# Adding the carried state on TensorE instead of VectorE, in a state-space layer with a mixture of experts

## What was changed

`tail_T` first multiplies the old state `xi` with the identity into the whole of `RR` (`start=True`), and then adds the four turned blocks of the contribution to it, as matrix products with the identity in place of transposes. `state` reads this sum in `RR` for its two products. VectorE's own sum, `state_sum`, and its place in the lists are gone. At a group's end the experts need the bank `RR`, so for the group's last tile ScalarE copies the sum to `zz` (`group_state`), and `state` reads that. `tail` now waits until the products with the transition have read `RR` (`x_done`).

```diff
@@ -70,7 +70,7 @@
 
 
 PRODUCTS, COPIES, SUMS, NORMS, NORMS_C, TAIL, TAIL_T, OUT = 1, 2, 0, 2, 4, 4, 6, 7
-MASK, UBAR, GATES, TILE_OUT, STATE_SUM, STATE = 2, 3, 5, 6, 7, 3
+MASK, UBAR, GATES, TILE_OUT, STATE = 2, 3, 5, 6, 3
 MID_STEPS = KP + OUT + 1
 
 A_STATS, A_XN, A_XNT = KP - 2, KP - 1, KP
@@ -532,6 +532,8 @@
                 n = u * NX + e
                 h = hh_of(u, n)
 
+                if whole(u) and e == 0:
+                    pe.wait_ge(z_done, u + 1)
                 if e >= 2:
                     pe.wait_ge(acc, acc_before(u, e - 1))
                 elif u == EARLY:
@@ -609,7 +611,7 @@
                 pe.wait_ge(ub_done, tile + 1)
                 pe.wait_ge(vt_done, min(NH * (tile + 1), TURNED))
                 if tile:
-                    pe.wait_ge(z_done, tile)
+                    pe.wait_ge(x_done, tile)
 
                     pe.wait_ge(acc, GT * NX * (tile // GT))
                 u = ub[tile % 2]
@@ -641,9 +643,11 @@
             def tail_T(tile):
 
                 pe.wait_ge(rts_done, tile + 1)
+                pe.matmul(RR[:], ident[:], xi[tile % 2][:].rearrange("p i d -> p (i d)"), start=True, stop=False)
                 for i in range(2):
                     for j in range(2):
-                        last = pe.transpose(RR[:, i * DI + j * 128:i * DI + (j + 1) * 128], rts[:, j, i, :], ident[:])
+                        last = pe.matmul(RR[:, i * DI + j * 128:i * DI + (j + 1) * 128], rts[:, j, i, :], ident[:],
+                                         start=False, stop=(i == 1 and j == 1))
                 last.then_inc(rt_done, 1)
 
             def op(tile):
@@ -882,6 +886,12 @@
                 act.activation(rts[:], RR[:].rearrange("p (j i n) -> p j i n", j=2, i=2), ACT.Copy)\
                     .then_inc(rts_done, 1)
 
+            def group_state(g):
+                act.wait_ge(rt_done, GT * (g + 1))
+                if g:
+                    act.wait_ge(x_done, GT * g)
+                act.activation(zz[:], RR[:].rearrange("p (i d) -> p i d", i=2), ACT.Copy).then_inc(z_done, 1)
+
             def norm2(u):
                 hb = h_read("xnT2", u)
                 g, c0, c1 = UNITS[u]
@@ -965,6 +975,7 @@
                         if k == F_DEN:
                             running_den(g + 1)
                 if g + 1 < NG:
+                    group_state(g)
                     front_late(g + 1, "u", 1)
                     front_late(g + 1, "z", 1)
                     norm2(g)
@@ -1229,23 +1240,20 @@
                 dve.tensor_tensor(m[:, 2:4], view(y, 0, (3 * TS, 2), (0, 2), (1, TS)),
                                   view(pr, W0 + o + 1, (0, 2), (SL, 2), (1, TS)), ALU.mult).then_inc(mul_done, 1)
 
-            def state_sum(tile):
-                dve.wait_ge(rt_done, tile + 1)
-
-                if tile:
-                    dve.wait_ge(xi_done, tile + 1)
-                dve.tensor_tensor(zz[:], xi[tile % 2][:], RR[:].rearrange("p (i d) -> p i d", i=2), ALU.add)\
-                    .then_inc(z_done, 1)
-
             def state(tile):
 
                 k = NH * (tile % GT)
                 dve.wait_ge(tr_done, tile // GT + 1)
-                dve.wait_ge(z_done, tile)
+                if tile % GT:
+                    dve.wait_ge(rt_done, tile)
+                    s = RR
+                else:
+                    dve.wait_ge(z_done, tile // GT)
+                    s = zz
                 pick = lambda col: view(tr, col * 2 * KP + k, (KP, 2), (1, NH), (0, HD))
                 full = lambda t: t[:].rearrange("p i (h d) -> p i h d", h=NH)
-                dve.tensor_tensor(full(x1), pick(0), view(zz, 0, (0, 2), (HD, NH), (1, HD)), ALU.mult)
-                dve.tensor_tensor(full(x2), pick(1), view(zz, DI, (0, 2), (HD, NH), (1, HD)), ALU.mult)\
+                dve.tensor_tensor(full(x1), pick(0), view(s, 0, (0, 2), (HD, NH), (1, HD)), ALU.mult)
+                dve.tensor_tensor(full(x2), pick(1), view(s, DI, (0, 2), (HD, NH), (1, HD)), ALU.mult)\
                     .then_inc(x_done, 1)
                 dve.wait_ge(x_done, tile)
                 dve.tensor_tensor(xi[tile % 2][:], x1[:], x2[:], ALU.add).then_inc(xi_done, 1)
@@ -1393,9 +1401,6 @@
                         fill_part(fill_op, mm, i0, n, part)
                 dve.wait_ge(fill, FILL_OPS * (g + 1))
                 for k in range(STEPS_OF[g]):
-                    for tile in due(g, k, STATE_SUM):
-                        if tile % GT < GT - 1:
-                            state_sum(tile)
                     if k < KP:
                         pair(KP * g + k)
                     for tile in due(g, k, OUT):
@@ -1425,7 +1430,6 @@
                     dve.wait_ge(x2_done, GT * (g + 1))
                     norm_stats(LN2, g)
 
-                    state_sum(GT * (g + 1) - 1)
                     matrices(g + 1, 0)
                     norm_apply(LN2, g)
                     matrices(g + 1, 1)
@@ -1433,7 +1437,6 @@
                     matrices(g + 1, 2)
             causal_g(NT * NH - 1)
             tile_out(END - 1)
-            state_sum(END - 1)
             router_max(EARLY)
             state(END)
             residual(END - 1)
```

## The program it belongs to

```python
def step(carry, inp):                      # one time step, 2048 of them, 4 heads
    y, v = carry                           # each 64 x 128 a head
    denom = 1.0 + dt * kdamp + dt ** 2 * A
    v = (v - dt * A * y + dt * u_t * Bv_t) / denom
    y = y + dt * v + dt * u_t * By_t
    o = einsum(y, Cy_t) + einsum(v, Cv_t)
    return (y, v), o

x = x + attention(layernorm(x))            # projections, convolution, the scan above, output projection
x = x + experts(layernorm(x))              # router, one shared and eight routed experts, 256 wide
```

## Baseline

| what | value |
|---|---|
| time, median of 3 runs | 568.67 us (568.64 to 570.19) |
| the profiled execution's own time | 575.02 us |
| its span | 573.3 us |
| TensorE (PE) busy | 436.3 us, 76% |
| VectorE (DVE) busy | 486.8 us, 85% |
| ScalarE (ACT) busy | 273.2 us, 48% |
| GpSimd (POOL) busy | 208.6 us, 36% |
| chain that ended last | PE 25%, DVE 24%, POOL 11%, issue 7%, ACT 2% |

### One profiled run, no edit

How to read it: one execution, slowest core, us unless ns; L and a number is a source line. 1 busy time by engine, 2 the same in 40 slices (tenths; PEclk the granted TensorE clock), 3 DMA queues, 4 the chain that set the end, 5 groups by cost and what they waited for, 6 DMA issues and landing times.

```text
span 573.3 us, 9315 instructions
## 1 busy us (share of the span) xinstructions
PE 436.3 (76%) x3220; PEld 354.0 (62%) x3220; DVE 486.8 (85%) x1206; ACT 273.2 (48%) x454; POOL 208.6 (36%) x269
## 2 busy tenths in 40 slices
PE   2933007998889937898789964989689974998997
PEld 1822006886756726786675744778575754787886
DVE  5389998989889998969989998979989998878642
ACT  1641232555656633436626633546546633443563
POOL 2021005667630006647740005756750004677200
PEclk9968557999999978979998986989998985999999
DMA  6400000000000010000000000000000000000000
GB/s 220 139 1 1 0 0 1 2 3 1 1 1 0 2 37 1 2 1 0 3 1 1 0 20 0 2 2 1 1 1 1 1 16 3 3 1 1 2 9 11
DMA packets 8433, 7.05 MB, mean 12 GB/s; under 512 B 1593, under 2 KB 7618, under 8 KB 8258
## 3 DMA queue, kind: packets, MB, share of 16 engines
q1 hardware_dynamic: 8386, 6.46, 3.7%
HBM read 5.41 MB, written 1.05 MB: 11 GB/s over the span
## 4 chain that ended last, share of the span: by engine, by line
PE 25%; DVE 24%; POOL 11%; issue 7%; ACT 2%; DVEq 0%; POOLq 0%; ACTq 0%
PE HB L516 4%; DVE tp L1112 3%; POOL vt L1506 3%; DVE xr L1329 3%; POOL big L1503 3%; PE HB L524 3%; PE RR L544 2%; DVE mm L1229 2%; PE OO L544 2%; DVE mm L1191 2%; DVE hist L1112 2%; POOL rinv L1523 2%; PE BC L562 2%; DVE pr L1191 2%; PE GV L544 1%
## 5 line engine op out<-in xcount | busy, mean ns | idle before, releaser
L1503 POOL TENSOR_TENSOR big<-mm 128x256 f32<-128x256 f32 x64 | 48.9, 763 | 263.0 <-DVE mm L1229 263.0
L562 PE MATMUL BC<-xnT,winT 128*128 128x128 f32 x512 | 77.0, 298 | 79.0 <-DVE mm L1229 78.8
L562 PEld LDWEIGHTS BC<-xnT,winT 128*128 128x128 f32 x512 | 68.5, 208 | 84.8 <-DVE mm L1229 81.3
L1506 POOL TENSOR_TENSOR vt<-mm 128x256 f32<-128x256 f32 x64 | 58.9, 921 | 0.0
L832 ACT ACTIVATE pr<-hist 128x512 f32<-128x512 f32 x32 | 34.0, 1115 | 51.3 <-DVE hist L1112 51.3
L516 PE MATMUL HB<-xnT,w 128*128 128x512 f32 x108 | 55.3, 641 | 2.2 <-ACT gtm L917 1.2
L584 PE MATMUL GV<-big,vt 128*128 128x128 f32 x256 | 45.1, 302 | 11.3 <-POOL vt L1506 11.3
L1112 DVE TENSOR_TENSOR tp<-big,hist 128x256 f32<-128x256 f32 x124 | 52.0, 420 | 1.4
L854 ACT ACTIVATE big<-GV 128x256 f32<-128x256 f32 x60 | 23.0, 384 | 61.7 <-PE GV L587 60.8
L1227 DVE TENSOR_TENSOR mm<-BC,pr 128x512 f32<-128x512 f32 x64 | 44.1, 688 | 4.9
L584 PEld LDWEIGHTS GV<-big,vt 128*128 128x128 f32 x256 | 36.6, 206 | 18.0 <-POOL vt L1506 15.5
(11 more groups left out here) (190 smaller groups left out, 1075.8 us busy)
## 6 DMA issues: line engine op xcount, KB each, us to landing
xr<-in_x SPq DMA_DIRECT2D x4, 256.0 KB, 4.9
winT<-in_w_inT SPq DMA_DIRECT2D x1, 1024.0 KB, 6.6
w<-in_rw SPq DMA_DIRECT2D x1, 1024.0 KB
out<-xr SPq DMA_DIRECT2D x3, 256.0 KB, 2.3
taps<-in_dw_wT SPq DMA_DIRECT2D x1, 512.0 KB, 4.1
w<-in_sw SPq DMA_DIRECT2D x2, 128.0 KB
out<-xr SPq DMA_DIRECT2D x2, 128.0 KB, 1.8
winT<-in_w_inT SPq DMA_DIRECT2D x1, 130.0 KB, 2.8
```

The source lines that it names most:

```text
L562: last = pe.matmul(b[:, j * TS:(j + 1) * TS], winT[:, col:col + NS], xt, start=True, stop=True)
L1503: pool.tensor_tensor(wt[q % 8][:], m[:, 0], m[:, 3], ALU.add)
L1506: pool.tensor_tensor(vt[q % 2][:], view(m, 5 * TS, (-3 * TS, 2), (1, TS)), view(m, 3 * TS, (TS, 2), (1, TS)), ALU.subtract).then_inc(wv_do ...
```

## Forecast, written ahead of the run

It took TensorE and VectorE as almost equally loaded, TensorE with least room. Plus 11.5 us in nine tiles and 1 us in six, minus 5.4 us for products and about 2 us slack, made 5 us slower: 573.5 us, between 565 and 580.

## Measured

Run time went up by 2.0%.

| what | before | after |
|---|---|---|
| time, median of all runs | 569.52 us (568.64 to 570.81, 10 runs) | 580.54 us (578.85 to 584.14, 10 runs) |
| ratio to the kernel before, 95% interval | | 1.020 (1.0172 to 1.0227) |
| the profiled execution's own time, its span | 575.02, 573.3 us | 579.07, 577.4 us |
| TensorE busy | 436.3 us | 447.8 us |
| VectorE busy | 486.8 us | 467.1 us |

The changed kernel is slower by 2.0%, 11 us.

What follows compares the result with a forecast made beforehand.

Steps and rivals of the forecast that it cites:

- TensorE's list gets 1.3 us longer in each of 15 tiles: Turned blocks plus identity product, ahead of the output projection: about 1.9 us instead of 0.60, 19 us in all.
- the nine tiles where VectorE waits at the residual: Nine tiles of 16 whose residual waits for the output projection: 1.3 us each lands on the path, 11.5 us.
- the other six: Remaining tiles: VectorE's saved 0.68 us and TensorE's added 1.3 us nearly even out, 1 us more.
- Minus 5.4 us for the products that read PSUM: VectorE's products with the transition in twelve tiles read PSUM, saving about 0.45 us each.
- slack swallows about 2 us: Allowance over the whole kernel: about 2 us of the added time disappears in slack.
- The strongest way to the other side: VectorE mostly sets the pace; half its 15.6 us saving counts, near 562 us; 22% for faster by over 0.3%.

## Review

### Why the prediction was wrong

Forecast were 573.5 us, between 565 and 580, which is 4.8 us over the 568.67 us known then; measured were 580.54, 11.0 us over the kernel before. The direction was right, the size was less than half of what came.

- **That TensorE's list gets 1.3 us longer in each of 15 tiles.** Right. The wide product and the turn as eight instructions take 1.31 us more than four transposes, 19.7 us in all. That they are enough for the whole loss is shown: with only TensorE's part made, and VectorE's sum kept at its size, the kernel took 585.43 us, 15.4 us over the kernel before. The main cause of the measured outcome is this work on an engine that was busy 15.56 of 15.56 us in the second tile, and 16.86 of 16.86 us after.
- **That it lands on the path only in the nine tiles where VectorE waits at the residual, and that in the other six VectorE's saving nearly evens it out.** This step failed. It put 11.5 us on the nine tiles and 1 us on the six. The second tile of each group had no wait of VectorE at its residual before, and still it grew, in the first group by 1.30 us (15.56 to 16.86), since TensorE, without a gap from residual to residual, was the pace there too; VectorE came on time with 14.94 us of work of its own. Taking that work off bought nothing there: with TensorE as before and only VectorE relieved, the tile took 15.54 us. Of the nine tiles, the first and the fourth of a group did grow, by 1.31 and 1.10 us with only TensorE's part made, but the third, which had a wait too, by only 0.28. Moving the new work behind the output projection took the wait from 34.4 to 16.7 us and the time only from 580.54 to 578.98 us (some 4 us by the lengths of the tiles, at the same clock). A row of waits counts where two lists meet, not which list sets the pace; in the second tile the busy share of TensorE from one residual to the next would have told it.
- **Minus 5.4 us for the products that read PSUM.** As VectorE's work it was right, and even low: the products that read PSUM had means of 675 and 680 ns after means of 916 and 895, and all 30 products together fell from 27.1 to 20.4 us. Taken off the time it was too much. With VectorE's sum and slow products gone and TensorE's four transposes kept (the old state is then left out of the sum), 15.5 us less of VectorE's work made the kernel only 2.2 us faster (567.87 us), nearly all of it in the third tile of each group, where TensorE was busy only 10.19 of 14.85 us and VectorE 13.58. So less than half of the 5.4 us was there to be had, the second part of the miss.
- **That slack swallows about 2 us.** Too little, though a larger figure would have put the forecast still lower. The third tile took the 1.31 us for 0.28 us when only TensorE's part was made, some 3 us in three groups, and the change of groups gave back 0.9 us in the changed kernel, by a way that was not foreseen: a later residual let VectorE's products miss GpSimd's, and they took 1.29 us instead of 2.00.
- **The strongest way to the other side, near 562 us, by TensorE's work falling into its waits for VectorE.** It didn't happen; in the second tile TensorE had no wait at all to fill, and in the fourth 0.43 us. Even VectorE's relief without any new TensorE work reached only 567.87 us. So VectorE does not set most of the pace.

On the products that read PSUM, the Trainium skill, SBUF — State Buffer, section "SBUF: two separate sides", says that a VectorE operation with two SBUF inputs and a GpSimd operation that reads SBUF take turns on a shared pair of ports, and that whoever comes second waits. The trace agrees with it beside GpSimd's `big` and `vt` (128x256): there single products with both operands in SBUF took up to 1.24 us, and with one operand in PSUM 0.68 us (means 916 and 895 ns before, 675 and 680 after). Beside GpSimd's small `rinv` (128x8) it does not: at 232.44 us of the profile before, a product with both operands in SBUF took 0.68 us too, though `rinv`, which also reads SBUF, ran from 231.77 for 1.66 us. Here the measurement decides: not every such GpSimd operation held a product up.

### What to carry to other kernels

Before work is moved from one engine to another, take the stretches that repeat (here from one residual to the next) and read each engine's busy time in each of them: an engine that is busy for the whole stretch takes every added instruction at full price, even if no one seems to wait for it. Here 1.31 us of new work cost 1.30 us where TensorE had been busy 15.56 of 15.56 us, and 0.28 us where it had been busy 10.19 of 14.85. Time taken off the other engine there comes back as its wait, and is worth something only in the stretches where it is the busier one. A wait that goes away when an instruction is moved, while most of the lost time stays, was a symptom.

### What the runs showed of the hardware

- In float32 a turn of a 128x128 block as a transpose is one instruction of TensorE, and as a product with the identity two, each some 0.11 us behind the last: the four blocks took 0.60 us one way and 1.05 us the other. A product of 128x512 with the identity held TensorE for 0.86 us.
- Freeing VectorE can slow what it does next, by bringing it beside GpSimd. In the kernel before, two products of SBUF data at the change of groups took 2.00 us, with GpSimd's product beside them in part. With the sum gone and nothing else delayed, they took 2.41 us, and GpSimd's instruction beside them 1.81 us instead of 1.31; with the residual late they hardly overlapped and took 1.29 and 1.31.
- Profiled runs differ by stretches of 3 to 7 us at half of TensorE's clock. The profile before had four of them in or near the tiles, and the profile after none, which hides most of the loss in the spans (4.1 us) that the medians show (11.0 us).
